# Attention's flags and score shifts moved into spare rows of the low keys and queries, and another order of the first loads and row tiles

## The diff under test

The one-row flag products of the scores are gone. Of the 64 spare rows of `k2` and `q2`, 32 now hold the shift and 32 the flags: the keys get min(flag, GUARD) on 16 rows for either query tile, the queries -GUARD on those rows. The keys' part is written once for each of the three buffers by VectorE in the rotation stage. The shift took two items of a head, "turn" (onto one row) and "spread" (onto all partitions by a product with ones); now one item in group 1 does both, as an f32 product of the maxima, repeated along the columns, with the identity. At the start, Wv is loaded ahead of the scales and has a maximum, a reduction over partitions and factors of its own; row tile 2 is normalised between Wv's splits and turned ahead of the first projection.

```diff
@@ loads of the first stage (rows_sync)
             load_x(0)
             load_x(1)
-            for m in range(3):
-                sp.dma_start(flat[:, m, :], scales[m]).then_inc(d_flat, 16)
             for k in range(KT):
                 sp.dma_start(wv_raw[:, k, :], wv_tiles[k]).then_inc(d_wv[k], 16)
+            load_x(2)
+            for m in range(3):
+                sp.dma_start(flat[:, m, :], scales[m]).then_inc(d_flat, 16)
             sp.dma_start(flags_in[:, :], flags).then_inc(d_flag, 16)
-            load_x(2)
+            load_x(3)
@@ GpSimd (rows_pool)
             pool.wait_ge(s_max, 1)
-            pool.partition_all_reduce(allmax[:, V_:D_ + 1], absmax[:, V_:D_ + 1], P,
+            pool.partition_all_reduce(allmax[:, V_:V_ + 1], absmax[:, V_:V_ + 1], P,
                                       bass.bass_isa.ReduceOp.max).then_inc(s_all, 1)
             root(2)
+            pool.wait_ge(s_max, 2)
+            pool.partition_all_reduce(allmax[:, G_:D_ + 1], absmax[:, G_:D_ + 1], P,
+                                      bass.bass_isa.ReduceOp.max).then_inc(s_all, 1)
+            rows_low(2)
@@ VectorE (rows_vector): Wv's maxima no longer wait for those of the scales
-            v.wait_ge(d_flat, 48)
-            for m, c in enumerate((G_, U_, D_)):
-                v.tensor_reduce(col(absmax, c), flat[:, m, :], AX_X, ALU.max, apply_absolute_value=True)
             for k in range(KT):
+                if k in (2, 5):
+                    turned_low(k // 3)
                 v.wait_ge(d_wv[k], 16)
@@ TensorE (rows_tensor)
             turn_rows(1)
+            turn_rows(2)
             pe.wait_ge(s_thi, 1)
@@ ScalarE (rows_scalar)
                              ).then_inc(s_wvhi, 1)
-            normal_rows(2)
+                if k == 2:
+                    normal_rows(2)
@@ items of attention
+        SPREAD_IN = 1
-                if g < 2 and 0 <= it + 1 < HEADS:
-                    here.append((("turn", "spread")[g], it + 1))
+                if g == SPREAD_IN and 0 <= it + 1 < HEADS:
+                    here.append(("spread", it + 1))
@@ item on TensorE
-            if what == "turn":
+            if what == "spread":
                 pe.wait_ge(s_nm, head + 1)
                 for t in range(QT):
-                    mm = pe.transpose(bank[0:1, t * P:(t + 1) * P], nm[:, head % 2, t:t + 1], ident[:, :])
-            elif what == "spread":
-                pe.wait_ge(s_xr, index_of["turn", head] + 1)
-                mm = pe.matmul(bank[:, 0:QW], ones_h[0:1, :], m16[0:1, head % 2, :], start=True, stop=True)
+                    mm = pe.matmul(bank[:, t * P:(t + 1) * P], nm[:, head % 2, t:t + 1].to_broadcast([P, P]),
+                                   ident[:, :], start=(t == 0), stop=(t == QT - 1), skip_group_check=True)
@@ item on VectorE
-            if what == "turn":
-                v.tensor_scalar(m16[0:1, head % 2, :], bank[0:1, 0:QW], 1.0 / (D * GUARD), shift[0:1, 1:2],
-                                ALU.mult, ALU.add).then_inc(s_xr, 1)
-            elif what == "spread":
+            if what == "spread":
                 need(v, s_S, 3 * (head - MR) + 3)
-                v.tensor_copy(q2[head % MR][D:P, :], bank[D:P, 0:QW]).then_inc(s_xr, 1)
+                v.tensor_scalar(q2[head % MR][D:MASK_FROM, :], bank[D:MASK_FROM, 0:QW], 1.0 / (SHIFT_ROWS * GUARD),
+                                shift[D:MASK_FROM, 1:2], ALU.mult, ALU.add).then_inc(s_xr, 1)
@@ new, called once for each r beside chunks 5 to 7 of the rotation
+        def mask_keys(v, r):
+            v.wait_ge(own_v.sem, own_v.at)
+            v.wait_ge(s_guard, MR)
+            v.tensor_copy(k2[r][MASK_FROM:P, :].rearrange("p (s k) -> p s k", k=P),
+                          mask_key[MASK_FROM:P, :].unsqueeze(2).to_broadcast([P - MASK_FROM, ST, P])
+                          ).then_inc(s_masked, 1)
@@ scores(y) of attention
-                    flagged = [s for s, _, _, kind in here if kind == "flag"]
-                    own = len(flagged) < len(here)
-                    mm = pe.matmul(bank.rearrange("p (s k) -> p s k", k=w)[:, 0:len(flagged), 0:P], ones_bf[0:1, :],
-                                   flags_bf[0:1, flagged[0] * P:(flagged[-1] + 1) * P].rearrange(
-                                       "p (s k) -> p s k", k=P), start=False, stop=not own, skip_group_check=True)
```

More of the change, by code:

```diff
@@ L54 @@
 P_SHIFT = float(np.log(16.0))
+SHIFT_ROWS = 32
+MASK_FROM = D + SHIFT_ROWS
+MASK_ROWS = (P - MASK_FROM) // 2
+QK_LEAST = 2.0 ** -8
+assert 2.0 ** -11 * QK_LEAST ** 2 * (MASK_ROWS * GUARD ** 2 - 2 ** 28) > 110
 MASKED = -(2.0 ** 100)
@@ L175, in build @@
         ones_bf = sb("ones_bf", [1, P], BF16)
-        ones_h = sb("ones_h", [1, P], F16)
-        flags_bf = sb("flags_bf", [1, NF * P], BF16)
+        flags_bf = sb("flags_bf", [1, NF], BF16)
         Q_, K_, O_, V_, G_, U_, D_ = range(7)
@@ L414, in build @@
         rinv = maxima[:, 20:24].rearrange("p (u j) -> p u j", u=2)
-        m16 = sb("m16", [1, 2, QW], F16, c_att)
+        mask_row = maxima[:, 24:26]
+        mask_query = maxima[:, 26:28]
+        mask_key = maxima[:, 32:32 + ST]
+        mask_part = maxima[:, 48:48 + ST]
         weight_in = heads_k[:, :, :].rearrange("p r s -> p (r s)").bitcast(F32).rearrange("p (u c) -> p u c", c=E)
@@ L614, in rows_pool @@
             load_codes(pool, 1)
-            rows_low(2)
             for i in range(ST):
@@ L619, in rows_pool @@
                 if i == FACTORS_AT:
-                    pool.wait_ge(s_max, 2)
+                    pool.wait_ge(s_max, 3)
                     pool.tensor_tensor(absmax[:, 0:3], absmax[:, 0:3], plus_half[:, 0:1].to_broadcast([P, 3]), ALU.pow
@@ L632, in rows_pool @@
                     pool_period(pool, h)
+        FLAT_AT = 5
         def rows_vector(v):
@@ L663, in v_low @@
                     scalar=QKV_DOWN, in1=rows[:, :, 0:D], op0=ALU.mult, op1=ALU.subtract).then_inc(s_vlo, 1)
-            v.memset(ones_bf[:, :], 1.0)
-            v.memset(ones_h[:, :], 1.0).then_inc(s_ones, 1)
+            v.memset(ones_bf[:, :], 1.0).then_inc(s_ones, 1)
             v.wait_ge(s_id, 7)
@@ L683, in rows_vector @@
             v.tensor_reduce(col(absmax, V_), vmax[:, :], AX_X, ALU.max).then_inc(s_max, 1)
+            row_statistics(2)
             v.wait_ge(s_all, 1)
-            powers(v, V_, D_ + 1)
+            powers(v, V_, V_ + 1)
             v.sem_inc(s_fac, 1)
+            row_scales(2)
+            v.wait_ge(d_flat, 48)
             for m, c in enumerate((G_, U_, D_)):
-                v.tensor_scalar(flat[:, m, :], flat[:, m, :], col(wfac, c), None, ALU.mult).then_inc(s_scaled, 1)
-            turned_low(0)
+                scaled = v.tensor_reduce(col(absmax, c), flat[:, m, :], AX_X, ALU.max, apply_absolute_value=True)
+            scaled.then_inc(s_max, 1)
             for k in range(KT):
+                if k == FLAT_AT:
+                    v.wait_ge(s_all, 2)
+                    powers(v, G_, D_ + 1)
+                    for m, c in enumerate((G_, U_, D_)):
+                        v.tensor_scalar(flat[:, m, :], flat[:, m, :], col(wfac, c), None, ALU.mult
+                                        ).then_inc(s_scaled, 1)
                 v.wait_ge(s_wvhi, k + 1)
@@ L694, in rows_vector @@
                                        ).then_inc(s_wvlo, 1)
-            turned_low(1)
-            row_statistics(2)
-            row_scales(2)
+            row_statistics(3)
+            turned_low(2)
             product(v, 2, [G_], 2.0 ** -24)
@@ L701, in rows_vector @@
             v.wait_ge(d_flag, 16)
-            v.tensor_copy(flags_bf[:, :], flags_in[:, :])
-            turned_low(2)
+            v.tensor_copy(flags_bf[:, :], flags_in.rearrange("p (s k) -> p s k", k=P)[:, :, 0])
             v.wait_ge(d_scaled, 48)
             v.memset(v_out[:, :, :].rearrange("p u (h c) -> p (u h) c", c=DV)[:, :, D:DV], 1.0).then_inc(s_ones, 1)
-            row_statistics(3)
             floor(v, 0)
@@ L725, in rows_vector @@
                 if i == FACTORS_AT + 1:
-                    v.wait_ge(s_all, 2)
+                    v.wait_ge(s_all, 3)
+                    v.tensor_scalar(allmax[:, Q_:K_ + 1], allmax[:, Q_:K_ + 1], QK_LEAST, None, ALU.max
+                                    ).then_inc(own_v.sem, own_v.one())
+                    v.wait_ge(own_v.sem, own_v.at)
                     powers(v, Q_, O_ + 1)
@@ L846, in build @@
         both, lower = (0, QW), (P, P)
-        GROUPS = [[(s, *both, "flag") for s in range(4)],
-                  [(s, *both, "flag") for s in range(4, NA)] + [(SLOT_A, *both, "mask")],
-                  [(s, *lower, "flag") for s in range(NA, NF)] + [(SLOT_B, *lower, "mask")]]
+        GROUPS = [[(s, *both) for s in range(4)],
+                  [(s, *both) for s in range(4, NA)] + [(SLOT_A, *both)],
+                  [(s, *lower) for s in range(NA, NF)] + [(SLOT_B, *lower)]]
         GROUP = 1024
-        assert all(sum(w for _, _, w, _ in g) == GROUP for g in GROUPS)
```

(49 more changed lines are left out.)

2 lines of the change are left out of this document (removed).

## The computation

```python
x = L0_attn_hidden_states                                   # (1, 2048, 1024)
# attention: 16 heads of 64, rotary on q and k, causal
q, k, v = (ln(x) @ W for W in (Wq, Wk, Wv))                 # 1024 x 1024 each
logits = where(causal, rot(q) @ rot(k).T, -1e9) / sqrt(64)
a = (softmax(logits) @ v) @ Wo
x = x + ln(a)
# FFN: weights of 4-bit codes (16 values) with one scale per block of 64
inter = silu(ln(x) @ Wg.T) * (ln(x) @ Wu.T)                 # 2752 wide
x = x + ln(inter @ Wd.T)
```

## Baseline

| what | value |
|---|---|
| time, median of 3 runs | 926.05 us (925.31 to 942.36) |
| the profiled execution | 924.52 us, span of the slowest core 922.7 us (core 5) |
| spans of the eight cores | 891.9 to 922.7 us |
| PE / ACT / DVE / POOL busy | 804.5 (87%) / 671.8 (73%) / 617.7 (67%) / 413.2 (45%) us |
| 70 to 230 us: PE / ACT busy, clock | 145.52 / 129.74 of 160 us, 0.94 |
| 230 to 420 us: PE / DVE busy, clock | 184.51 / 131.99 of 190 us, 0.85 |
| 520 to 570 us: PE / DVE / ACT / POOL busy, clock | 41.80 / 45.36 / 42.00 / 38.08 of 50 us, 0.92 |
| 570 to 620 us: PE / DVE / ACT / POOL busy, clock | 42.96 / 41.71 / 38.23 / 34.78 of 50 us, 0.84 |

### One profiled run, no edit

The page is one execution under the profiler, slowest core; times in us unless marked ns, Lnnn a source line. Parts: engine busy times, 40 slices in busy tenths (PEclk is TensorE's granted clock), DMA queues, the critical chain, the costliest instruction groups (busy, mean ns, idle before and its releaser), DMA issues.

```text
span 922.7 us, 13749 instructions; the slowest of 8 cores (891.9 to 922.7 us)
## 1 busy us (share of the span) xinstructions
PE 804.5 (87%) x5129; PEld 460.2 (50%) x5129; DVE 617.7 (67%) x906; ACT 671.8 (73%) x789; POOL 413.2 (45%) x297
## 2 busy tenths in 40 slices
PE   1599999939999999997967888888787999999984
PEld 1245444414444444443534555555545767776752
DVE  6756656644288776787876889788456665476664
ACT  3469978956397888987975878787644997777671
POOL 3144434413344444533764677676723333232331
PEclk9989999978888888998967988899777888888998
DMA  8677999956968779897698988798334998678921
GB/s 272 203 187 210 209 282 297 277 168 149 240 142 227 184 184 234 223 233 166 142 221 187 257 199 218 179 260 241 109 78 129 202 273 204 156 191 188 195 62 46
DMA packets 83669, 180.53 MB, mean 196 GB/s; under 512 B 10001, under 2 KB 40465, under 8 KB 83474
## 3 DMA queue, kind: packets, MB, share of 16 engines
q1 hardware_dynamic: 72370, 156.05, 61.9%
q0 software_dynamic: 9504, 17.31, 13.3%
q10 hardware_dynamic: 1728, 6.29, 2.5%
HBM read 155.34 MB, written 41.57 MB: 213 GB/s over the span
## 4 chain that ended last, share of the span: by engine, by line
PE 55%; DVE 15%; DMA 10%; ACT 6%; issue 6%; POOL 4%; SPq 2%; DVEq 0%; ACTq 0%; POOLq 0%
PE low_banks L1052 15%; PE high_banks L1580 12%; PE high_banks L761 8%; DMA dq<-scaled_scales 6%; PE low_banks L1598 6%; ACT dq L272 3%; DVE maxima L924 2%; PE low_banks L1215 2%; PE high_banks L902 2%; DMA heads_low<-in_x 2%; PE high_banks L1245 2%; PE low_banks L1217 2%; DVE dq L296 2%; DVE dq L302 2%; DMA dq<-in_wv 2%
## 5 line engine op out<-in xcount | busy, mean ns | idle before, releaser
L272 ACT ACTIVATE dq<-dq 128x1024 f32<-128x1024 f32 (+1 forms) x396 | 389.1, 1046 | 12.0 <-DVE dq L292 12.0
L761 PE MATMUL high_banks<-wv_pair,hT_all 128*128 128x512 f16 x720 | 165.3, 391 | 0.4 <-DVE v_out L661 0.3
L1195 POOL TENSOR_TENSOR pt_pair<-probs,pt_pair 128x1024 f16<-128x1024 f32 x48 | 114.6, 2394 | 57.4 <-ACT probs L1283 40.4
L286 POOL TENSOR_TENSOR stage<-dq,stage 128x1024 f16<-128x1024 f32 x42 | 93.1, 2216 | 82.3 <-DVE stage L282 82.0
L302 DVE SCALAR_TENSOR_TENSOR dq<-dq 128x1024 f32<-128x1024 f32 x66 | 96.4, 1461 | 42.4 <-DMA dq<-scaled_scales 41.7
L761 PEld LDWEIGHTS high_banks<-wv_pair,hT_all 128*128 128x128 f16 x720 | 71.6, 100 | 88.0 <-issue 20.0
L296 DVE SCALAR_TENSOR_TENSOR dq<-dq 128x1024 f32<-128x1024 f32 x66 | 109.8, 1664 | 7.1 <-ACT dq L272 6.9
L1052 PE MATMUL low_banks<-hT_all,wt_pair 128*128 128x512 f16 (+1 forms) x552 | 113.5, 372 | 0.0
L1580 PE MATMUL high_banks<-heads_low,hT_all 128*128 128x256 f16 (+1 forms) x864 | 98.6, 284 | 6.3 <-DVE heads_low L1466 6.3
L1052 PE MATMUL low_banks<-hT_all,heads_k 128*128 128x512 f16 (+1 forms) x408 | 101.8, 418 | 0.0
L1034 POOL TENSOR_TENSOR r_pair<-rot,r_pair 128x512 f16<-128x512 f32 (+1 forms) x40 | 56.5, 1414 | 85.0 <-ACT r_pair L1077 85.0
(11 more groups left out here) (156 smaller groups left out, 1250.1 us busy)
## 6 DMA issues: line engine op xcount, KB each, us to landing
dq<-scaled_scales SPq DMA_DIRECT2D x132, 256.0 KB, 7.7
weight_units<-stage SPq DMA_DIRECT2D x42, 512.0 KB, 8.8
hT_all<-weight_units SPq DMA_DIRECT2D x42, 512.0 KB, 10.4
v_rows<-v_out SPq DMA_DIRECT2D x16, 520.0 KB, 9.2
v_in<-v_rows SPq DMA_DIRECT2D x8, 1040.0 KB, 9.7
heads_low<-in_x SPq DMA_DIRECT2D x16, 512.0 KB, 9.9
k_pairs<-r_pair SPq DMA_DIRECT2D x32, 256.0 KB, 6.7
heads_k<-k_pairs SPq DMA_DIRECT2D x64, 128.0 KB, 5.0
```

The costliest lines, as they stand in the source:

```text
L272: a.activation(to, from_, ACT.Prelu, bias=bias, scale=scale, alpha=slope).then_inc(s_bend, 1)
L286: pool.tensor_tensor(target(n)[:, 1, :], left[:, n % LEFTS, :], target(n)[:, 0, :], ALU.subtract).then_inc(s_wlo, 1)
L761: mm = pe.matmul(vp[:, i % 2, n, :], hT[:, a, k, i * P:(i + 1) * P], wv_pair[:, b, k, n * CH:(n + 1) * CH], start=(k == 0 and a == b), sto ...
L1195: pool.tensor_tensor(pt_pair[:, y % PT_RING, 1, :], probs[:, y % 2, :], pt_pair[:, y % PT_RING, 0, :], ALU.subtract).then_inc(s_plo, 1)
```

## Timing with the edit

Run time went up by 2.5%.

The kernel became slower: 948.3 us (median of 6 runs) against 926.12 us for the kernel before (6 runs). The ratio of comparable runs is 1.0247, with a 95% interval of 1.0131 to 1.0362. Forecast were 905 us and a gain. In some executions the cores of one half of the chip get a lower clock and take longer, so a median is that of all runs, while a ratio compares only those without this.

What follows compares the result with a forecast made beforehand. The prediction took TensorE's order to set most of attention's pace, with ScalarE and VectorE close behind. Its terms, 14 + 6 + 3.5 - 1.5 - 1 = 21 us gained, gave 905 us, range 890 to 921 us.

Steps and rivals of the forecast that it cites:

- The flags cost 0.30 us each, and half of 29 us comes back, 14 us: Attention, TensorE: six flag products a head over 16 heads make 29 us; half, 14 us, counted as gained.
- The single item gains 6 us of TensorE's wait for the maxima: Attention: turn item's wait for maxima, some 20 us; placed a group later with one hand-over fewer, 6 us gained.
- the f32 product costs about what the two items did: Attention, TensorE: the new f32 product costs about what turn and spread together did; no term in the sum.
- the other engines' work per head stays: Attention: work per head outside TensorE stays; a reason for counting only half the flags' 29 us, 14 us.
- Row tile 2 turned ahead, and Wv earlier, give back 3.5 us of TensorE's idle time: Start: TensorE stands from 44.3 to 49.3 us before V's second tile; 3.5 us expected back.
- the later first projection: Start: the first projection itself begins later; named without a size.
- The mask copies, 1.5 us against: Three VectorE mask copies of 2048 columns and small operations ahead of the rotation cost 1.5 us.
- The clock, 1 us against: Whole kernel: a denser TensorE gets a lower granted clock, costing 1 us.
- The way to the other side: Codes' work and loads pace attention, removed time becomes waiting, clock lower, start later, mask copies stay: 931 us; slower 0.04.
- The chance of 0.04 for "slower": Whole kernel: chances were faster by over 2% 0.57, within 2% 0.39, slower 0.04.

## Looking back

### Why the prediction was wrong

**The main cause.** The kernel got 2.5% slower (ratio 1.0247, interval 1.0131 to 1.0362; medians 948.3 us against 926.12) through two losses, neither of them on the instructions that the change was sized by.

- In attention, VectorE's low split of Wo, which the diff leaves alone, fell behind GpSimd: 33.0 us for eight instead of 10.2 us, up to 6.99 us for one, with TensorE waiting behind it. Attention, first to last score, took 211.8 us instead of 195.2, and the eight heads beside which the splits stand took 117.5 instead of 98.5. With the change's attention part alone it took 210.4 us and the kernel 935.16 us; with the split replaced there by a maximum of the same tile, which reads one operand, it took 182.7 us and the kernel 907.0 us (before: 916.79).
- At the start, the second reduction over partitions and the row work put behind the first delay V's first projection from 30.4 to 54.2 us and V's second tile from 48.1 to 66.2. GpSimd stands 5.8 to 9.7 us on its way to each reduction and 7.2 to 7.4 us on its way back. With the change's start alone V ended 15 us later, attention began 8 us later, and the kernel took 925.32 us against 916.79. With one reduction instead of two, the first projection began at 44.0 instead of 54.0 us and V ended 8.8 us earlier; a gain in the kernel's time was not resolved. The first projection's start is not what V's end hangs on: with GpSimd's work on row tile 2 moved ahead of the reductions it began at 44.8 us and V ended no earlier (255.3 us against 252.4). In four kernels V's end followed the time at which VectorE gets its first codes, which GpSimd asks for behind its reductions; that link was not tried by itself.

**"The flags cost 0.30 us each, and half of 29 us comes back, 14 us."** The direction was right, the size too high. Put back into the kernel that has only the change's attention part, the flag products cost 5.5 us of attention (215.9 against 210.4 us), 6.0 and 7.4 us on the two cores whose splits wait equally long in both kernels, and 1.5 us in the last four heads, which have no split (6 us for 16 heads, if all were like them).

**"The single item gains 6 us of TensorE's wait for the maxima."** Flags and item together are worth at most 12.5 us of attention (195.2 before, 182.7 with the split replaced by a maximum), where the prediction had 20; the kernel before was not run with that replacement, so part of the 12.5 may be its own. In the last four heads, free of splits in every kernel, the gain was 2.7 us (41.3 against 44.0), which makes 11 us for 16 heads as an estimate. In the first four nothing was gained (52.9 against 51.9 us); there TensorE waited once for the load of queries, 9.3 us instead of 0.9. The wait itself didn't go as predicted: ahead of its shift item TensorE waited for the maxima 17.0 us before, 13.0 us in the kernel as changed, and 29.4 us with the split replaced (core 1). That the f32 product costs about what the two items did holds: from its start to the next product 0.55 us, against 0.38 and 0.21 us for the two before (core 1).

**The step that failed in attention** is "the other engines' work per head stays": a change in it was put at nothing, without a reason. The durations were taken to be properties of the instructions, but those of VectorE with two operands in the state buffer depend on who starts first. Before, VectorE's split began 0.48 us ahead of GpSimd's subtraction (543.84 and 544.32) and took 1.28 us; after, it began 0.38 us behind it (544.31 and 543.93) and waited through three subtractions in a row. Being early costs GpSimd 0.7 us, being late costs VectorE 5.7 us. The removed flags alone did not turn the order, since with them put back the splits still take 30.3 us on the median core; that leaves the single item, its place and the order around it, which is only argued and was not tried alone.

The Trainium skill, "SBUF — State Buffer", section "Who interferes with whom", states that a VectorE instruction with two inputs from the state buffer contends with a GpSimd instruction that reads it, that one with a single input outside the fast modes does not, and that issue order decides who blocks. The traces agree: 6.99 us with two inputs, 1.21 us with one, in the same place beside the same queue. The maximum that took 1.21 us also writes less than the split, so the runs don't separate its input from its output. The wait lasted over three GpSimd instructions one behind the other.

**"Row tile 2 turned ahead, and Wv earlier, give back 3.5 us of TensorE's idle time."** This is the step that failed at the start, together with the later first projection, which was named but had no term in the sum. Of the 5 us, 3.34 were a wait for GpSimd's low rows and the rest was the turn of the row tile itself. So the work moved forward needs GpSimd, and the trace before already showed that engine standing 9.06 us without a visible cause ahead of its one reduction. Its return was hidden behind 14.29 us of idle time put down to VectorE. The change laid one return and a whole second round on the path. Measured: 18 us later for the second tile (66.2 against 48.1), not 3.5 us earlier.

**The mask copies, 1.5 us against.** Nothing speaks against it: the three copies took 1.22 us each on VectorE in the rotation, and the stage from Q's first to K's last product took 221.9 us (223.7 before). No run had the copies alone.

**The clock, 1 us against.** In the profiled executions it went the other way: the cores' mean granted clock was 0.871 to 0.908 before and 0.918 to 0.931 after. That TensorE's longer waits are the cause is not shown, as another execution of the kernel before had a mean of 0.932 over its cores. The higher clock fits with the slowest core's span growing by 26 us (922.7 to 948.7), less than the 30 us by which the median core's last gate and up product moved (889.5 to 919.5 us).

**The way to the other side** that was named, with the codes' work pacing attention and removed time turned into waiting (931 us), had the waiting and the later start of the first projection right, but neither GpSimd's part in that start nor the place in attention, and its time was still 17 us too low. The chance of 0.04 for "slower" was far too small.

### What to carry to other kernels

Before giving an engine less to do, look at which two-operand VectorE instructions run within half a microsecond of GpSimd work: their duration depends on who is first, and GpSimd work queued back to back turns a lost race into a wait for the whole queue. Where such an instruction can be moved to a time when GpSimd is idle, that is worth trying; it was not tried here. Count a reduction over partitions on GpSimd as a round trip of 13 to 18 us (as measured here) in which its ordinary work stands still, place it where that is hidden, and don't split one into two without need.

### What the runs showed of the hardware that was not expected

- GpSimd's changes between ordinary work and the reduction over partitions, on core 1 of five kernels: 8.5 to 9.7 us on the first way there, 5.8 us on one that followed some 15 us later, 7.1 to 9.3 us back, all without a record. The way there begins with the end of the last ordinary operation, not with the data: with one small operation moved from behind the reduction to ahead of it, ending at 24.66 us, the reduction came at 33.29 us instead of 25.24, though its data was ready at 25.04.
- A VectorE split of 1.27 us took 6.99 us behind three consecutive subtractions of GpSimd, on every core and for every second split, while GpSimd, when second, lost only 0.7 us.
- A product of one row (1x256) delayed the next score product by 0.30 us (0.41 us from start to start instead of 0.11), but 96 of them cost only 5.5 us of attention when put back, as TensorE doesn't set the pace alone.
